# VectorE operations with at most one wide SBUF input, in a batched four-layer graph network

## The chip, the core and the metric

The kernel runs on one core of one Trainium2 chip. The metric is the device time of one execution in microseconds (us), the median of several runs. The core has five engines that run side by side and are ordered only by semaphores: TensorE (PE; its weight loads are listed as PEld), VectorE (DVE), ScalarE (ACT), GpSimd (POOL) and SyncE (SP, which here only issues DMAs). TensorE writes its results to PSUM, eight banks of 512 fp32 columns per partition; VectorE and ScalarE reach PSUM and SBUF, GpSimd only SBUF.

## The reference, cut to what matters

There are 128 graphs with 128 nodes and 256 features each. Every graph passes four residual layers; before each of them stands a layer norm with a ReLU.

```python
h = max(layernorm(x), 0); x = x + L0(h, adj)   # relu([h, (adj @ h) / deg] @ W.T)
h = max(layernorm(x), 0); x = x + L1(h, adj)   # attention over adj, two hops
h = max(layernorm(x), 0); x = x + L2(h, adj)   # two hypergraph convolutions
h = max(layernorm(x), 0); x = x + L3(h, adj)   # gated softmax over the nodes

# L1, the part that the change touches most
e = leaky_relu(sj[:, None, :] + si[:, :, None] + ab[0], 0.2)
alpha = A * exp(e)
transition = alpha / (sum(alpha, -1) + 1e-12)
for k in range(3):
    H = H + Xk @ Wk[k] + bk[k]
    Xk = transition @ Xk
```

Layer 2 uses two columns per graph that the change also touches: `d_inv`, one over a node's sum of hyperedge weights (0 where that sum is not positive), and `rho`, that sum's companion times `d_inv`. Layer 3 ends with a softmax over the nodes; `p_col` holds its probabilities as a column.

## The kernel before, in words

A graph's 128 nodes lie on the 128 partitions, so a [128, 256] tile is one graph's features. The kernel is a software pipeline over the graphs. Each engine runs a loop of steps (`run_steps`), and in step `t` it goes through a hand-written table of pairs (piece, back) in the order of the table: the piece is run for graph `t - back`. So all engines work on several graphs in each step, and the order of instructions on an engine is that table, repeated for each step. Nothing else sets the order. Between engines there are only semaphores: each piece waits until the count of its inputs has come to `g.n + 1` and raises its own. Tiles that are needed over several steps have 4 slots or 2 slots.

Matrix products with weights are made in three passes: the input is copied to a rounded `_hi` tile by ScalarE, VectorE subtracts it to get the `_lo` tile, and TensorE multiplies hi by hi, hi by lo and lo by hi (`by_weight`, all through L907). These are most of TensorE's instructions.

The attention of layer 1 for one graph passes four engines. TensorE spreads the scores into bank B1 (`l1_spread`, L995). ScalarE makes `z_lin` (L547) and its exponential `z_exp` (L549). VectorE multiplies by the adjacency and sums the rows in one instruction (`attention`, L802, output `alpha`), adds 1e-12 (L807), takes the reciprocal (L811) and scales `alpha` by it (`transition`, L815, output `trans`). TensorE transposes `trans` (`l1_transpose`, L1000), and ScalarE copies the result for the two hops. In TensorE's table the 12 wide products `l1_products10` and `l2_hidden` stand between the spread and this transpose.

GpSimd runs the small powers of the layer norms (`rstd`, L359, five per step), the shifts (L373), the scaled sums `s_rstd` for layer 2 (L388) and seven elementwise passes over 256 columns. SyncE issues the loads of the constants at the start, then per graph three loads and one store, each behind waits in its own queue.

In tables of rows below, `bank` is any PSUM bank, `h` any of h0 to h3, and `sh_hi`, `sh_lo` the split input of `l2_hidden`.

## Time and profile before

| | |
|---|---|
| Time, median of 3 runs | 1641.35 us (1640.29 to 1641.39) |
| Time of the profiled execution | 1640.56 us |
| Its span, first to last instruction | 1638.8 us |
| Mean granted TensorE clock | 0.991 of full speed |
| PE / DVE / ACT / POOL busy | 96% / 83% / 70% / 71% |
| Step length in the steady part | 12.3 us per graph |

The profile is of one execution on the chip. A busy share tells how long an engine had an instruction in flight; the ends of matmuls are modelled and overlap with the next one's start, so the distance between the starts of two matmuls is the better measure of TensorE's pace. In a timeline, the number in square brackets is the time for which the engine was idle before the instruction, and what released it. The first 60 us and the last 40 us or so are the filling and the draining of the pipeline; between them each step looks like the next.

### The profile page before, as it was taken

The numbers are of one execution on the slowest core, as the hardware profiler recorded it, in microseconds if no ns is written. First come the engines' busy times: TensorE is split into PE (matmuls) and PEld (weight loads), VectorE is DVE, ScalarE is ACT, GpSimd is POOL, SyncE is SP. The second block draws the span as 40 slices with busy tenths as digits, with TensorE's granted clock in tenths as the row PEclk, the third lists the DMA queues.
The fourth block names the chain that finished last, engine by engine and source line by source line (L and its number), as shares of the span: only waits on it lengthen the run. The fifth ranks groups of instructions, "written<-read, shape, count | busy, mean of one in ns | idle before, by whom it ended". The sixth has DMA issues, their size and how long they took to land.

```text
span 1638.8 us, 34227 instructions
## 1 busy us (share of the span) xinstructions
PE 1572.1 (96%) x9256; PEld 1341.2 (82%) x9256; DVE 1362.2 (83%) x5779; ACT 1145.4 (70%) x3211; POOL 1163.8 (71%) x2323
## 2 busy tenths in 40 slices
PE   5999999999999999999999999999999999999996
PEld 3788888888888888888888888888888888888885
DVE  3788888888888888888888888888888888888885
ACT  3677777777777777777777777777777777777763
POOL 2677777777777777777777777777777777777772
PEclk7999999999999999999999999999999999999998
DMA  4001111111111111101111111101101111110100
GB/s 133 27 30 39 31 30 39 31 30 38 33 30 36 33 30 36 34 30 34 36 30 33 37 30 33 37 30 32 38 30 32 38 30 31 40 30 30 36 11 16
DMA packets 78733, 56.81 MB, mean 35 GB/s; under 512 B 9168, under 2 KB 78160, under 8 KB 78544
## 3 DMA queue, kind: packets, MB, share of 16 engines
q1 hardware_dynamic: 78544, 54.63, 11.2%
q8 instruction: 77, 1.26, 0.3%
q14 instruction: 112, 0.92, 0.2%
HBM read 37.82 MB, written 16.78 MB: 33 GB/s over the span
## 4 chain that ended last, share of the span: by engine, by line
PE 72%; DVE 19%; issue 4%; ACT 4%; POOL 1%; SPq 0%; DMA 0%; DVEq 0%; POOLq 0%; ACTq 0%
PE bank L907 63%; DVE trans L815 6%; ACT sh_hi L564 3%; DVE stats L690 3%; PE bank L1000 2%; DVE alpha L802 2%; DVE inc_t L740 2%; PE bank L955 2%; PE bank L1044 2%; DVE d_inv L782 2%; PE bank L980 2%; DVE row_eps L807 1%; PE bank L1060 1%; DVE row_inv L811 1%; DVE e_inv L870 1%
## 5 line engine op out<-in xcount | busy, mean ns | idle before, releaser
L359 POOL TENSOR_TENSOR rstd<-mean_var,minus_half 128x1 f32<-128x1 f32 x640 | 353.8, 553 | 184.3 <-DVE mean_var L695 152.3
L488 ACT ACTIVATE h<-x,shift,rstd 128x256 f32<-128x256 f32 x384 | 228.0, 594 | 30.2 <-POOL shift L373 30.1
L690 DVE BATCH_NORM_STATS2 stats<-x 128x6 f32<-128x256 f32 x384 | 162.9, 424 | 39.0 <-POOL x L400 32.9
L907 PE MATMUL bank<-w_hi,h1t_hi 128*128 128x258 f32 (+1 forms) x512 | 184.6, 361 | 2.2 <-DVE h1t_lo L792 2.2
L907 PE MATMUL bank<-w_lo,h1t_hi 128*128 128x258 f32 (+1 forms) x512 | 173.1, 338 | 0.0
L907 PE MATMUL bank<-w_hi,h1t_lo 128*128 128x258 f32 (+1 forms) x512 | 172.7, 337 | 0.0
L400 POOL TENSOR_TENSOR x<-hop_max,x1b 128x256 f32<-128x256 f32 x128 | 95.0, 742 | 100.1 <-DVE hop_max L821 100.0
L907 PE MATMUL bank<-w_hi,sz_lo 128*128 128x256 f32 x512 | 143.6, 280 | 0.0
L907 PE MATMUL bank<-w_hi,sz_hi 128*128 128x256 f32 x512 | 143.5, 280 | 0.0
L907 PE MATMUL bank<-w_lo,sz_hi 128*128 128x256 f32 x512 | 143.3, 280 | 0.0
L412 POOL TENSOR_SCALAR base_r<-beta_w,rho 128x256 f32<-128x256 f32 x128 | 61.6, 482 | 109.9 <-DVE rho L787 109.6
L537 ACT ACTIVATE h1t_hi<-bank 128x256 fp32r<-128x256 f32 x128 | 49.3, 385 | 128.1 <-PE bank L980 128.1
L907 PE MATMUL bank<-s_rstd,r 128*128 128x128 f32 x1024 | 136.7, 277 | 0.0
L373 POOL TENSOR_SCALAR shift<-mean_var,rstd 128x1 f32<-128x1 f32 x384 | 102.8, 268 | 37.8
L907 PE MATMUL bank<-w_hi,h0t_hi 128*128 128x512 f32 x256 | 126.8, 495 | 2.0 <-DVE h0t_lo L733 2.0
L907 PEld LDWEIGHTS bank<-s_rstd,r 128*128 128x128 f32 x1024 | 125.9, 194 | 0.0
L907 PE MATMUL bank<-w_hi,h3t_hi 128*128 128x512 f32 x256 | 123.7, 483 | 0.9 <-DVE h3t_lo L847 0.9
L695 DVE BATCH_NORM_AGGREGATE mean_var<-stats 128x2 f32<-128x9 f32 x640 | 119.7, 187 | 0.4
L569 ACT ACTIVATE r<-r 128x512 f32<-128x512 f32 x128 | 80.8, 632 | 53.7 <-DVE r L831 53.6
L573 ACT ACTIVATE sz_hi<-bank 128x512 fp32r<-128x512 f32 x128 | 76.5, 598 | 59.5 <-PE bank L907 59.5
L815 DVE TENSOR_SCALAR trans<-alpha,row_inv 128x128 f32<-128x128 f32 x128 | 106.4, 832 | 0.0
L379 POOL TENSOR_TENSOR x<-agg_relu,x_in 128x256 f32<-128x256 f32 x128 | 101.7, 794 | 6.6 <-ACT agg_relu L525 6.6
(144 smaller groups left out, 5584.7 us busy)
## 6 DMA issues: line engine op xcount, KB each, us to landing
x_in<-x SPq DMA_DIRECT2D x128, 128.0 KB, 2.2
out<-y SPq DMA_DIRECT2D x128, 128.0 KB, 1.7
adj_t<-adj_tr SPq DMA_DIRECT2D x128, 64.0 KB, 1.8
adj_in<-adj SPq DMA_DIRECT2D x128, 64.0 KB, 1.9
w<-wk SPq DMA_DIRECT2D x3, 256.0 KB, 4.9
w<-w0t SPq DMA_DIRECT2D x2, 256.0 KB, 2.9
w<-w1t SPq DMA_DIRECT2D x1, 512.0 KB, 4.6
w_raw<-w2t SPq DMA_DIRECT2D x1, 512.0 KB, 4.7
```

What stands on the lines that cost most here:

```text
L359: pool.tensor_tensor(r, mean_var[n][:, g.s, 1:2], minus_half[:], ALU.pow)\
L373: pool.tensor_scalar(shift[n][:, g.s:g.s + 1], mean_var[n][:, g.s, 0:1], scale[:, g.s:g.s + 1], -1.0, ALU.mult, ALU.mult)\
L379: pool.tensor_tensor(x1[:, g.s, :], agg_relu[:, g.s2, :], x_in[:, g.s, :], ALU.add)\
L400: pool.tensor_tensor(x2[:, g.s, :], hop_max[:, g.s2, :], x1b[:, g.s2, :], ALU.add)\
L412: pool.tensor_scalar(base_r[:, g.s2, :], beta_w2[:], rho[:, g.s:g.s + 1], 1.0, ALU.mult, ALU.mult)\
L488: act.activation(dst, src, ACT.Relu, bias=shift[n][:, g.s:g.s + 1], scale=rstd[n][:, g.s:g.s + 1]).then_inc(done, 1)
L569: act.activation(r1[:, g.s2, :], r0[:], ACT.Relu).then_inc(r1_done, 1)
L573: act.activation(sz_hi[:], A2[:, 0:H], ACT.Copy).then_inc(sz_hi_done, 1)
L690: dve.bn_stats(stats[n][:, 0:6], src).then_inc(stats_done[n], 1)
L695: dve.bn_aggr(mean_var[n][:, g.s, :], stats[n][:]).then_inc(aggr_done[n], 1)
L815: dve.tensor_scalar(trans[:], alpha[:], row_inv[:], None, ALU.mult).then_inc(trans_done, 1)
L907: mm = pe.matmul(dst, a, b, start=start and i == 0, stop=stop and i == len(pairs) - 1, skip_group_check=not (start and stop))
```

## The change

Five kinds of edits.

1. Attention stays in PSUM. `z_exp` and `alpha` are no longer SBUF tiles: ScalarE writes the exponential to columns 256 to 383 of bank B1, VectorE's multiply reads it there (its other input, `adj_in`, is in SBUF) and writes its product to columns 128 to 255 of B1, and `transition` reads that.
2. Three VectorE operations on columns, `d_inv`, `rho` and `p_col`, take their second column as a per-partition scalar of a `tensor_scalar`.
3. `edge_lo_part`, a subtraction of 128x2 elements, moves from VectorE to GpSimd.
4. Two waits are added: `adjm` for `agg3_done` of the graph that used its slot before, and `hidden` for `dinv_done`.
5. The tables of all five engines are written in another order. Most of the difference is where a step begins (so `DEPTH` is 8 instead of 9, and many `back` numbers change by one). SyncE issues the loads of the constants in another order and stores after it loads.

```diff
-                act.activation(z_exp[:], z_lin[:], ACT.Exp).then_inc(exp_done, 1)
+                act.activation(B1[:, 2 * N:3 * N], z_lin[:], ACT.Exp).then_inc(exp_done, 1)
...
-                dve.tensor_tensor_reduce(alpha[:], z_exp[:], adj_in[:, g.s, :], 1.0, 0.0, ALU.mult,
+                dve.tensor_tensor_reduce(B1[:, N:2 * N], B1[:, 2 * N:3 * N], adj_in[:, g.s, :], 1.0, 0.0, ALU.mult,
                                          ALU.add, row_sum[:]).then_inc(alpha_done, 1)
...
-                dve.tensor_scalar(trans[:], alpha[:], row_inv[:], None, ALU.mult).then_inc(trans_done, 1)
+                dve.tensor_scalar(trans[:], B1[:, N:2 * N], row_inv[:], None, ALU.mult).then_inc(trans_done, 1)
...
-                dve.scalar_tensor_tensor(d_inv[:, g.s:g.s + 1], s_sums[:, g.s, N:N + 1], 0.0, d_rec[:, g.s2:g.s2 + 1],
-                                         ALU.is_gt, ALU.mult).then_inc(dinv_done, 1)
+                dve.tensor_scalar(d_inv[:, g.s:g.s + 1], s_sums[:, g.s, N:N + 1], 0.0, d_rec[:, g.s2:g.s2 + 1],
+                                  ALU.is_gt, ALU.mult).then_inc(dinv_done, 1)
...
-                dve.tensor_tensor(rho[:, g.s:g.s + 1], s_sums[:, g.s, N + 1:N + 2], d_inv[:, g.s:g.s + 1], ALU.mult)\
-                    .then_inc(d_done, 1)
+                dve.tensor_scalar(rho[:, g.s:g.s + 1], s_sums[:, g.s, N + 1:N + 2], d_inv[:, g.s:g.s + 1], None,
+                                  ALU.mult).then_inc(d_done, 1)
...
+                dve.wait_ge(dinv_done, g.n + 1)
                 dve.wait_ge(w1_done, g.n + 1)
...
-                dve.tensor_tensor(p_col[:], e_col[:], e_inv[:], ALU.mult).then_inc(p_done, 1)
+                dve.tensor_scalar(p_col[:], e_col[:], e_inv[:], None, ALU.mult).then_inc(p_done, 1)
...
+            def edge_lo_part(g):
+                pool.wait_ge(bhi_done, g.n + 1)
+                pool.tensor_tensor(edge[:, g.s2, LO + N:INV_LO + 1:INV_LO - LO - N], adj_t[:, g.s, 0:N + 1:N],
+                                  edge[:, g.s2, HI + N:INV_HI + 1:INV_HI - HI - N].bitcast(F32), ALU.subtract)\
+                    .then_inc(blo_done, 1)
...
+                wait(act, agg3_done, g.n - SLOTS + 1)
                 act.activation(adjm_t[:, g.s, :], adj_t[:, g.s, 0:N], ACT.Copy,
...
-                    (load_rows, 1), (store, 9), (load, 0)):
+                    (load_mask, 0), (load_hops, 0), (load_qk, 0), (load_v, 0), (load_rows, 5),
+                    (load_bias, 4), (load, 0), (store, 8)):
```

TensorE, in the middle of a step. Before, the transpose of `trans` (L1000) follows the last product of `l2_hidden`, then come the transposes of h0 (L955) and of h3 (L1044):

```order
L907 MATMUL bank<-w_hi,sh_lo 128x512
L1000 MATMUL bank<-ident,trans 128x128 [waits trans_done]
L955 MATMUL bank<-ident,h 128x128 [waits s_copied,h0_done]
L955 MATMUL bank<-ident,h 128x128
L1044 MATMUL bank<-ident,h 128x128 [waits e_row_done,h3_done]
L1044 MATMUL bank<-ident,h 128x128
```

and now:

```order
L907 MATMUL bank<-w_hi,sh_lo 128x512
L1044 MATMUL bank<-ident,h 128x128 [waits e_row_done,h3_done]
L1044 MATMUL bank<-ident,h 128x128
L1000 MATMUL bank<-ident,trans 128x128 [waits trans_done]
L955 MATMUL bank<-ident,h 128x128 [waits s_copied,h0_done]
L955 MATMUL bank<-ident,h 128x128
```

The two transposes of h3 stand ahead of the one of `trans`; further on `l3_aggregate` (not shown) has moved behind the transposes of h1 and the incidence product. The rest of TensorE's cycle is in the same order.

VectorE, from the low part of sh to `trans`. Before:

```order
L825 TENSOR_TENSOR sh_lo<-bank,sh_hi 128x256 [waits sh_hi_done]
L740 TENSOR_SCALAR inc_t,edge_size<-adj_t 128x128 [waits s_done,adj_t_loaded1]
L690 BN_STATS stats<-x_in 128x6 [waits x_loaded1,deg_done]
L802 ISA alpha,row_sum<-z_exp,adj_in 128x128 [waits exp_done]
L802 ISA row_sum 128x1
L807 TENSOR_SCALAR row_eps<-row_sum 128x1 [waits alpha_done]
L773 TENSOR_SCALAR d_max<-s_sums 128x1 [waits s_copied]
L870 RECIPROCAL e_inv<-e_sum 128x1 [waits e_row_done]
L811 RECIPROCAL row_inv<-row_eps 128x1 [waits row_eps_done]
L782 SCALAR_TENSOR_TENSOR d_inv<-s_sums,d_rec 128x1 [waits drec_done]
L815 TENSOR_SCALAR trans<-alpha,row_inv 128x128 [waits row_inv_done]
```

and now:

```order
L824 TENSOR_TENSOR sh_lo<-bank,sh_hi 128x256 [waits sh_hi_done]
L700 BN_AGGR mean_var<-stats 128x2 [waits stats_done0]
L767 TENSOR_TENSOR s_sums<-bank,s_hi 128x130 [waits s_hi_done]
L801 ISA bank,row_sum<-bank,adj_in 128x128 [waits exp_done]
L801 ISA row_sum 128x1
L806 TENSOR_SCALAR row_eps<-row_sum 128x1 [waits alpha_done]
L870 RECIPROCAL e_inv<-e_sum 128x1 [waits e_row_done]
L781 TENSOR_SCALAR d_inv<-s_sums,d_rec 128x1 [waits drec_done]
L810 RECIPROCAL row_inv<-row_eps 128x1 [waits row_eps_done]
L772 TENSOR_SCALAR d_max<-s_sums 128x1 [waits s_copied]
L814 TENSOR_SCALAR trans<-bank,row_inv 128x128 [waits row_inv_done]
```

The incidence compare and the statistics of `x_in` have left the place ahead of the attention multiply, and a mean and the sum `s_sums` stand there; `d_max` is behind `row_inv`, and `bank` stands for `z_exp` and `alpha`.

GpSimd, from the power of layer 3 to `s_rstd`. Before, `s_rstd` was made ahead of this piece, and the piece was:

```order
L359 TENSOR_TENSOR rstd<-mean_var,minus_half 128x1 [waits aggr_done4]
L388 TENSOR_SCALAR s_rstd<-s_sums,rstd 128x128 [waits sz_done,rstd_done4]
L365 TENSOR_SCALAR rstd_deg<-rstd,deg_max 128x1 [waits deg_clamped,rstd_done0]
L373 TENSOR_SCALAR shift<-mean_var,rstd_deg 128x1 [waits rstd_deg_done]
L359 TENSOR_TENSOR rstd<-mean_var,minus_half 128x1 [waits aggr_done3]
L373 TENSOR_SCALAR shift<-mean_var,rstd 128x1 [waits rstd_done3]
L395 TENSOR_TENSOR x1b<-x,bk_sum 128x256 [waits x1_done]
L379 TENSOR_TENSOR x<-agg_relu,x_in 128x256 [waits agg_relu_done]
```

and now:

```order
L357 TENSOR_TENSOR rstd<-mean_var,minus_half 128x1 [waits aggr_done3]
L377 TENSOR_TENSOR edge<-adj_t,edge 128x2 [waits bhi_done]
L371 TENSOR_SCALAR shift<-mean_var,rstd 128x1 [waits rstd_done3]
L383 TENSOR_TENSOR x<-agg_relu,x_in 128x256 [waits agg_relu_done]
L357 TENSOR_TENSOR rstd<-mean_var,minus_half 128x1 [waits aggr_done4]
L392 TENSOR_SCALAR s_rstd<-s_sums,rstd 128x128 [waits sz_done,rstd_done4]
```

`edge` has come in from VectorE, and the power of layer 4 (`rstd` behind `aggr_done4`) with `s_rstd` now stands behind the power and the shift of layer 3 and the sum of x1.

## Rows read from the trace of the kernel before

**Rows 1.** The page: span, busy time of TensorE, its granted clock in 40 slices.
```profile
span 1638.8 us, 34227 instructions
...
PE 1572.1 (96%) x9256; PEld 1341.2 (82%) x9256; DVE 1362.2 (83%) x5779; ACT 1145.4 (70%) x3211; POOL 1163.8 (71%) x2323
...
PEclk7999999999999999999999999999999999999998
```

**Rows 2.** The page: the chain that ended last, its shares by line.
```profile
PE bank L907 63%; DVE trans L815 6%; ACT sh_hi L564 3%; DVE stats L690 3%; PE bank L1000 2%; DVE alpha L802 2%; DVE inc_t L740 2%; PE bank L955 2%; PE bank L1044 2%; DVE d_inv L782 2%; PE bank L980 2%; DVE row_eps L807 1%; PE bank L1060 1%; DVE row_inv L811 1%; DVE e_inv L870 1%
```

**Rows 3.** Waits: who waited for whom; total us, times, longest us.
```profile
POOL rstd L359 <- DVE mean_var L695: 152.3, 133, 7.4
...
PE bank L1000 <- DVE trans L815: 29.5, 125, 0.5
```

**Rows 4.** Timeline of TensorE, one step: start us, us, instruction, idle before it.
```profile
809.60 0.61 PE L907 MATMUL bank<-s_sums,h 128*128 128x128 f32 x4
...
812.48 0.39 PE L907 MATMUL bank<-w_lo,sh_hi 128*128 128x512 f32 x1
812.71 0.39 PE L907 MATMUL bank<-w_hi,sh_lo 128*128 128x512 f32 x1
813.33 0.33 PE L1000 MATMUL bank<-ident,trans 128*128 128x128 f32 x1 [0.23 <-DVE trans L815]
813.49 0.38 PE L955 MATMUL bank<-ident,h 128*128 128x128 f32 x2
813.71 0.38 PE L1044 MATMUL bank<-ident,h 128*128 128x128 f32 x2
813.93 1.06 PE L907 MATMUL bank<-s_rstd,r 128*128 128x128 f32 x8
```

**Rows 5.** Timeline of VectorE, the same step.
```profile
810.66 0.42 DVE L825 TENSOR_TENSOR sh_lo<-bank,sh_hi 128x256 fp32r<-128x256 f32 x1 [0.30 <-ACT sh_hi L564]
...
811.54 0.35 DVE L802 CUSTOM_DVE_ANT_0 alpha<-z_exp,adj_in 128x128 f32<-128x128 f32 x1
...
812.07 0.15 DVE L870 RECIPROCAL e_inv<-e_sum 128x1 f32<-128x1 f32 x1
...
812.43 0.84 DVE L815 TENSOR_SCALAR trans<-alpha,row_inv 128x128 f32<-128x128 f32 x1
```

**Rows 6.** Timeline of GpSimd, the same step.
```profile
809.20 0.37 POOL L388 TENSOR_SCALAR s_rstd<-s_sums,rstd 128x128 f32<-128x128 f32 x1
...
810.13 0.55 POOL L359 TENSOR_TENSOR rstd<-mean_var,minus_half 128x1 f32<-128x1 f32 x1
810.78 0.27 POOL L373 TENSOR_SCALAR shift<-mean_var,rstd 128x1 f32<-128x1 f32 x1
...
811.70 0.80 POOL L379 TENSOR_TENSOR x<-agg_relu,x_in 128x256 f32<-128x256 f32 x1
812.45 0.74 POOL L418 TENSOR_TENSOR base_h<-x2b,h 128x256 f32<-128x256 f32 x1
```

**Rows 7.** Timeline of ScalarE, the same step.
```profile
810.92 0.31 ACT L549 ACTIVATE z_exp<-z_lin 128x128 f32<-128x128 f32 x1
...
811.66 0.59 ACT L488 ACTIVATE h<-x,shift,rstd 128x256 f32<-128x256 f32 x1
...
812.65 0.39 ACT L501 ACTIVATE adjm_t<-adj_t,mask_sb 128x128 f32<-128x128 f32 x1
```

**Rows 8.** One tile's instructions (trans): min/median/max ns.
```profile
L815 DVE TENSOR_SCALAR trans<-alpha,row_inv x128: 285/840/845, 43.0 to 1599.1; 128x128 f32<-128x128 f32 x128
```

**Rows 9.** One tile's instructions (neg_max): min/median/max ns.
```profile
L865 DVE TENSOR_REDUCE neg_max<-bank x128: 247/280/292, 83.3 to 1634.8; 128x1 f32<-128x128 f32 x128
```

**Rows 10.** One tile's instructions (rstd): min/median/max ns.
```profile
L359 POOL TENSOR_TENSOR rstd<-mean_var,minus_half x640: 542/549/1550, 23.0 to 1627.1; 128x1 f32<-128x1 f32 x160
```

**Rows 11.** Timeline of the start, all engines.
```profile
21.02 0.68 DVE L671 COPY w<-bank 128x512 f32<-128x512 f32 x1
...
25.59 0.60 ACT L494 ACTIVATE h<-x_in,shift,rstd_deg 128x256 f32<-128x256 f32 x1 [1.32 <-POOL shift L373]
```

More of the change, by code:

```diff
@@ L14 @@
 EPS = 1e-5
-DEPTH = 9
+DEPTH = 8
 class Graph:
@@ L163, in build @@
         z_lin = sb("z_lin", [P, N])
-        z_exp = sb("z_exp", [P, N])
-        alpha = sb("alpha", [P, N])
         row_sum = sb("row_sum", [P, 1])
@@ L427, in step @@
             def step(t, k):
-                for piece, back in ((base_x, 4), (rstd4, 5), (hidden_scale, 5), (degree_scale, 1),
-                    (shift0, 1), (rstd3, 6), (shift3, 6), (x1_bias, 3), (x1_sum, 2), (base_h2, 4),
-                    (base_beta, 4), (rstd1, 2), (shift1, 2), (rstd0, 0), (x2_sum, 3), (base_sum, 5),
-                    (rstd2, 3), (shift2, 3)):
+                for piece, back in ((rstd1, 3), (shift1, 3), (base_sum, 6), (x2_sum, 4), (degree_scale, 1),
+                    (shift0, 1), (rstd2, 4), (shift2, 4), (base_beta, 4), (base_x, 4), (rstd3, 6),
+                    (edge_lo_part, 1), (shift3, 6), (x1_sum, 2), (rstd4, 5), (hidden_scale, 5), (rstd0, 0),
+                    (base_h2, 4), (x1_bias, 3)):
                     if (g := in_flight(t, k, back, G)):
@@ L592, in step @@
             def step(t, k):
-                for piece, back in ((hi_w1, 0), (edge_columns, 0), (hi_k10, 0), (hi_gates, 0), (hi_mv, 0),
-                    (hi_k2u, 0), (hi_w2, 0), (h1_hi, 2), (gb_copy, 1), (norm2, 3), (s_hi_copy, 1),
-                    (g2s_copy, 2), (agg_scale, 1), (sh_hi_copy, 3), (scores, 2), (softmax, 6), (norm3, 5),
-                    (norm0, 0), (adjm, 2), (trans_copy, 2), (l0_copies, 0), (h3_hi, 5), (sz_hi_copy, 4),
-                    (q1_copy, 2), (hidden_relu, 3), (norm1, 1), (t_copy, 5), (edge_scale, 0)):
+                for piece, back in ((hi_gates, 0), (hi_k2u, 0), (edge_columns, 0), (hi_w2, 0), (hi_w1, 0),
+                    (hi_k10, 0), (hi_mv, 0), (norm1, 2), (hidden_relu, 4), (h1_hi, 2), (gb_copy, 1),
+                    (t_copy, 6), (norm0, 0), (s_hi_copy, 1), (norm2, 3), (g2s_copy, 2), (agg_scale, 1),
+                    (sh_hi_copy, 3), (scores, 2), (adjm, 2), (softmax, 6), (norm3, 5), (h3_hi, 5),
+                    (trans_copy, 2), (l0_copies, 0), (edge_scale, 0), (q1_copy, 2), (sz_hi_copy, 4)):
                     if (g := in_flight(t, k, back, G)):
@@ L758, in edge_hi_part @@
                     .then_inc(bhi_done, 1)
-            def edge_lo_part(g):
-                dve.wait_ge(bhi_done, g.n + 1)
-                dve.tensor_tensor(edge[:, g.s2, LO + N:INV_LO + 1:INV_LO - LO - N], adj_t[:, g.s, 0:N + 1:N],
-                                  edge[:, g.s2, HI + N:INV_HI + 1:INV_HI - HI - N].bitcast(F32), ALU.subtract)\
-                    .then_inc(blo_done, 1)
             def s_sum(g):
@@ L885, in step @@
             def step(t, k):
[L886 to L895 removed]
+                for piece, back in ((fill_scores, 0), (scale_mask, 0), (lo_k2u, 0), (scale_w2, 0),
+                    (lo_gates, 0), (degree_clamp, 1), (x2_relu, 5), (node_rho, 5), (sz_lo_part, 7),
+                    (lo_w1, 4), (stats2, 5), (edge_clamp, 2), (mean2, 5), (h1_lo, 4), (stats4, 6),
+                    (gate, 8), (lo_k10, 3), (edge_inv, 2), (gate_scale, 8), (lo_mv, 4), (x3_sum, 7),
+                    (degree_inv, 2), (mean4, 6), (stats3, 7), (stats0, 1), (edge_hi_part, 2), (si_add, 4),
+                    (mean3, 7), (row_max, 8), (sh_lo_part, 5), (mean0, 1), (s_sum, 3), (attention, 4),
+                    (attention_eps, 4), (softmax_inv, 8), (node_inv, 4), (attention_inv, 4),
+                    (node_clamp, 3), (fill_mv, 1), (transition, 4), (softmax_p, 8), (stats1, 3),
+                    (lo_w2, 1), (result, 8), (mean1, 3), (h3_lo, 7), (h0_lo, 2), (incidence, 1),
+                    (hidden, 5), (degree, 0), (node_rec, 3), (sum_bias, 2)):
                     if (g := in_flight(t, k, back, G)):
```

21 lines of the change are left out of this document (5 added, 16 removed).

## The prediction

> **What bounds the kernel now.** I read the page first: its busy shares and the clock over the span, then the chain that ended last, then the waits, and last one step of the timeline on each engine. The page shows TensorE busy for 1572.1 of 1638.8 us, and its granted clock at or near the upper level, 2.4 GHz, in all slices but the first [rows 1]. The chain runs through TensorE's products for 63% of the span, and its second largest share, 6%, is one VectorE instruction, `trans` at L815 [rows 2]. So TensorE sets the pace, and VectorE breaks into it at one place.
>
> The waits say where. TensorE's matmul of L1000, the transpose of `trans`, waited 125 times for `trans`, 29.5 us in all, so 0.236 us per step, and in a pipeline over 128 graphs that is nearly every step [rows 3]. That is idle time by the modelled ends of matmuls. What a step loses is larger and is read from starts: the last two products before the transpose start 0.23 us apart (812.48 and 812.71), the transpose starts 0.62 us after the last (813.33) [rows 4]. The loss is 0.62 - 0.23 = 0.39 us per step. The other way gives the same: 0.236 idle plus the 0.16 us by which a product's 0.39 us reach over its 0.23 us place makes 0.396. Times 125 that is 49 us. It is the only wait of TensorE that comes back in each step, so without it TensorE's own work would be the bound.
>
> Why is `trans` late? It is a 128x128 fp32 `tensor_scalar` with both ends in SBUF, and it takes 840 ns in the median, but 285 ns at its fastest [rows 8]. In the step shown it starts at 812.43 and ends at 813.27, 0.08 us after GpSimd's pass over 256 columns ends (812.45 + 0.74 = 813.19); the pass before that one ends at 812.50 [rows 5, 6]. It looks like an instruction that cannot run beside a GpSimd pass. The page "SBUF — State Buffer" of the Trainium skill, section "Who interferes with whom", says that VectorE shares one pair of SBUF ports with GpSimd, takes it in its two-port modes (a `tensor_scalar` from SBUF to SBUF can) or for the second of two SBUF inputs, and that the loser waits for the whole instruction. By that rule the trace agrees: the end of `trans` follows the end of the pass.
>
> **The change, part by part.**
>
> *`trans` reads PSUM.* It then takes between 247 ns, the fastest `neg_max`, and 840 ns, its time now, if the delay has another cause. `neg_max` is the nearest row, a VectorE instruction over 128 PSUM columns with a median of 280 ns, within 292 at the worst although GpSimd works beside it [rows 8, 9]. I take 0.28 us: 0.56 us less per step. A rule that speaks against the edit is in the skill's page "VectorE: DVE Perf Modes", section "Why PSUM operands drop a tier": an fp32 operation with a PSUM operand loses its double rate. The fastest `trans` now, 285 ns, may be at that double rate; the 64 columns more at the page's 0.96 GHz would make an estimated 0.35 us. By the one or the other the gain is 0.49 to 0.56 us, above the 0.39 us that are to be covered.
>
> *When `trans` can start.* Its place in the old order gives a start of 812.43 [rows 5]. Ahead of the attention multiply the compare and the 256 column statistics make room for a mean and one 130 column sum, shorter work, so 811.54 is the latest start for it; `z_exp` is there at 810.92 + 0.31 = 811.23 [rows 5, 7]. One thing moves the other way: ScalarE now runs `adjm` ahead of the softmax row that `e_inv` needs, and `e_inv` stands ahead of `trans`. That row is ready by 811.66 now, when ScalarE is already past it; with `adjm`'s 0.39 us it is ready by 812.05, and `e_inv` starts at 812.07 [rows 5, 7]. So `trans` ends by 812.43 + 0.28 = 812.71. TensorE needs it at 812.71 + 0.23 = 812.94 in the old order. In the new one the transposes of h3 are ahead of it and take 0.22 us (813.71 to 813.93) [rows 4], so 813.16. The slack is 0.23 us from the shorter `trans`, 0.45 us with the move. The wait goes, and the gain is all of it: 0.39 us a step, 49 us.
>
> *Alpha, `d_inv`, `rho`, `p_col`.* These are VectorE time behind or ahead of `trans`. With the wait gone VectorE is not the bound (it was busy for 83%, 1362 us, and gives more back), so I count them as 0; their cover is TensorE's 12 products while the attention runs. Both ends: nothing, and the 0.39 us of the wait that is counted above.
>
> *The transposes of h3 are earlier.* They wait for h3, which ScalarE now makes after `adjm`: start at most 811.66 + 0.39 = 812.05, end 812.64, against a place on TensorE at 812.94. 0.3 us remain [rows 4, 7]. Cost 0; in the old order the slack was 1.46 us, so this cover has become thin.
>
> *`edge_lo_part` on GpSimd, and `s_rstd` late.* This is the riskier part. No row shows a GpSimd add of two columns. The nearest are its column instructions: 0.27 us for a shift, 0.549 us for a power in the median and 1.55 us for a power at the worst [rows 6, 10]. I take 0.3 us (it is a plain subtraction, as cheap as a shift) and keep 0.27 and 1.55 as ends. Queued behind it in GpSimd are shift 3, the sum of x1, the power of layer 4 and `s_rstd`, for which TensorE waits at the product with r. Before, `s_rstd` was made at 809.20, 4.7 us ahead of its use at 813.93 [rows 4, 6]. Now, counted from TensorE's start of `l2_smooth` (809.60 = 0): the power of layer 3 starts at 0.53 now and, with the statistics of `x_in` ahead of its mean on VectorE, at about 0.7. Then 0.65 (power and handoff, 810.13 to 810.78), the new 0.3, shift 0.23, sum 0.75 (811.70 to 812.45), power and handoff 0.65, `s_rstd` 0.37: ready at 3.65 [rows 6]. TensorE uses it at 813.93 - 809.60 - 0.39 = 3.94. Slack 0.3 us, cost 0. From 0.6 us for `edge_lo_part` on, each further tenth costs TensorE a tenth. GpSimd as a whole has room: it waits 152.3 us for means alone [rows 3] and gets at most 128 x 0.3 = 38 us more.
>
> *The added waits, l3_aggregate's new place, SyncE.* `adjm`'s wait is for an aggregate of the step before; `dinv_done` is raised earlier in the same VectorE step. Behind `adjm` on ScalarE stand the softmax and h3, behind `hidden` the sum deg and `hop_max`; none is held. `l3_aggregate` behind the transposes of h1 changes no count of work. SyncE's store now follows the load, so the load of `x_in` waits behind the result; its data are used a whole step later. Together 0.
>
> *Filling and draining.* Ahead of the first statistics VectorE no longer copies the fused weights (0.68 us), so the first h0, now at 25.59, comes some 0.7 us earlier [rows 11]. The weights' low parts and the biases are moved between early steps by SyncE and VectorE and can give or cost a few us. I take -1, ends -3 and +4.
>
> **Sum.** Span 1638.8 - 49 - 1 = 1588.8 us. The profiled execution took 1640.56, 1.8 more than its span, and the median of the runs, 1641.35, is 0.8 above that execution: 1588.8 + 1.8 + 0.8 = 1591.4 us. That is 3.0% faster.
>
> **Rivals.**
>
> *A new, smaller wait.* The two slacks of 0.3 us are sums over rows of another order, and one may be short by 0.45. With `edge_lo_part` at 0.75 us, `s_rstd` comes 0.15 us late in each step: 125 x 0.15 = 19 us are lost, 1610 us. For it: two slacks went from 1.46 and 4.7 us to 0.3. Against it: durations on GpSimd hardly vary (542 and 549 ns are minimum and median of 640 powers [rows 10]), and the start I took for the chain is the late one.
>
> *No change.* The delay of `trans` follows it into PSUM (it would wait on VectorE's own pipeline or on its scalar `row_inv`, not on GpSimd) and takes 0.84 us again. Against it stands the 285 ns row. The move alone would then still give 0.22 of 0.39 us: 125 x 0.22 = 27 us, 1614 us. For a time within 0.2% of 1641, that would have to meet a late `s_rstd` as well, 0.2 us per step.
>
> *Slower: GpSimd becomes the one that is waited for.* `edge_lo_part` costs as much as the slowest power, 1.55 us, in each step (it writes a rounded type in two places 130 columns apart, which no GpSimd row shows). Then `s_rstd` is ready at 3.65 + 1.25 = 4.9, 0.96 us after its place. The step gets longer by 0.96 - 0.39 = 0.57 us: 125 x 0.57 = 71 us, 1641 + 71 = 1712 us. It decides for slower from 1.0 us on (0.3 + 0.3 + 0.39). For it: that form has no row. Against it: the 1.55 us stand at the very start, all steady powers take a third of that.
>
> **How the numbers follow.** Forecast, all of the wait gone: 0.72. A partly filled gain, 1600 to 1616 us, `trans` unchanged included: 0.16. Within 0.2% of now: 0.04. Slower: 0.08. What the measurement of this kernel can tell from no change is about 0.2%, 3 us, so faster is 0.72 + 0.16 = 0.88. The range reaches from 1587 (the start's gain of 3 us and a bit of the VectorE time at the end) to 1614, the rivals with a part of the gain; with the tails of the first case it leaves out less than 2 in 10. The forecast's own range is 1587 to 1597.
>
> **What would show it.** In the profile after: `trans` and the multiply near 0.28 us each, `d_inv` well under its time now; no row of TensorE waiting for `trans`; steps 11.9 instead of 12.3 us; the transpose of `trans` 0.22 us after the first of h3. Wrong if TensorE waits in each step for h3 (ScalarE), for `s_rstd` (GpSimd) or for `sh_lo`; if `trans` stays above 0.5 us; if `edge` on GpSimd takes over 0.6 us; or if the first steady step starts more than 4 us later than now.

## The result and the profile after

| | before | after |
|---|---|---|
| median, us | 1641.03 (4 runs, 1640.29 to 1641.39) | 1580.29 (4 runs, 1578.15 to 1580.92) |
| span of the profiled execution, us | 1638.8 | 1579.1 |
| TensorE busy | 96% | 98% |
| VectorE busy, us | 1362.2 | 1291.2 |
| `trans`, median ns | 840 | 351 |
| one steady step, us | 12.32 | 11.87 |

The ratio is 0.9628, with a 95% interval of 0.9611 to 0.9645. The changed kernel is 3.7% faster; 3.0% was forecast, and the time lies 11 us below the forecast and 7 us below the low end of its range.

The page of the changed kernel first, its busy row and its granted clock, which answer to [rows 1], and the chain that ended last, which answers to [rows 2]:

```profile
span 1579.1 us, 34478 instructions
...
PE 1544.9 (98%) x9256; PEld 1354.5 (86%) x9256; DVE 1291.2 (82%) x5651; ACT 1107.9 (70%) x3211; POOL 1168.1 (74%) x2451
...
PEclk7999999999999999999999999999999999999998
...
PE 97%; DVE 1%; ACT 0%; issue 0%; POOL 0%; DMA 0%; SPq 0%; POOLq 0%; DVEq 0%; ACTq 0%
```

The VectorE instruction `trans`, 6% of the chain before, is gone from it. TensorE has 97% of the chain. Its busy time fell by 27 us with the same 9256 matmuls: 125 times 0.16 us, by which a product no longer reaches into a wait [rows 4], are 20, and a transpose shorter by 56 ns (below) makes the other 7.

One step of the changed kernel, around the transpose of `trans`, on TensorE (start us, us, instruction); it answers to [rows 4]:

```profile
806.79 0.39 PE L907 MATMUL bank<-w_hi,sh_lo 128*128 128x512 f32 x1
807.02 0.38 PE L1044 MATMUL bank<-ident,h 128*128 128x128 f32 x2
807.24 0.27 PE L1000 MATMUL bank<-ident,trans 128*128 128x128 f32 x1
807.35 0.38 PE L955 MATMUL bank<-ident,h 128*128 128x128 f32 x2
807.57 0.39 PE L907 MATMUL bank<-s_rstd,r 128*128 128x128 f32 x2
```

Read the starts. From the last product to the first product with `s_rstd` are 807.57 - 806.79 = 0.78 us; the same instructions took 813.93 - 812.71 = 1.22 us before [rows 4]. That is 0.44 us per step, and no row waits any more. VectorE and GpSimd in the same step, which answer to [rows 5, 6]:

```profile
805.35 0.29 DVE L801 CUSTOM_DVE_ANT_0 bank<-bank,adj_in 128x128 f32<-128x128 f32 x1
...
805.99 0.16 DVE L870 RECIPROCAL e_inv<-e_sum 128x1 f32<-128x1 f32 x1
...
806.37 0.35 DVE L814 TENSOR_SCALAR trans<-bank,row_inv 128x128 f32<-128x128 f32 x1
```
```profile
805.18 0.74 POOL L383 TENSOR_TENSOR x<-agg_relu,x_in 128x256 f32<-128x256 f32 x1
805.87 0.55 POOL L357 TENSOR_TENSOR rstd<-mean_var,minus_half 128x1 f32<-128x1 f32 x1
806.52 0.37 POOL L392 TENSOR_SCALAR s_rstd<-s_sums,rstd 128x128 f32<-128x128 f32 x1
```

`trans` ends at 806.37 + 0.35 = 806.72 and TensorE takes it at 807.24: 0.52 us of slack. The multiply at L801 runs in 0.29 us beside GpSimd's pass of 0.74 us. `s_rstd` is there at 806.89, 0.68 us ahead of its use at 807.57.

**Where the 59.7 us of span went.** The starts of L1000 cut both executions into the same pieces:

| stretch | before, us | after, us | difference |
|---|---|---|---|
| start to the first L1000 | 43.33 | 41.34 | -1.99 |
| first to fourth | 30.94 | 30.11 | -0.83 |
| fourth to 127th, 123 steps | 1514.91 (12.316 each) | 1459.66 (11.867 each) | -55.25 |
| last step | 10.86 | 10.76 | -0.10 |
| last L1000 to the end | 38.76 | 37.23 | -1.53 |

So 55 of 60 us are 0.449 us in each of 123 steady steps. The wait for `trans` [rows 3, 4] is gone, and TensorE's own work is now the step.

### The profile page after: what moved, and what is told of

The parts are those of the page before. It is cut to its first block, busy times and chain, and to the rows that moved or that the text cites. A ratio compares the mean times of both kernels' runs of the same rounds, so it can differ in the third digit from the quotient of the medians.

```text
span 1579.1 us, 34478 instructions
## 1 busy us (share of the span) xinstructions
PE 1544.9 (98%) x9256; PEld 1354.5 (86%) x9256; DVE 1291.2 (82%) x5651; ACT 1107.9 (70%) x3211; POOL 1168.1 (74%) x2451
## 4 chain that ended last, share of the span: by engine, by line
PE 97%; DVE 1%; ACT 0%; issue 0%; POOL 0%; DMA 0%; SPq 0%; POOLq 0%; DVEq 0%; ACTq 0%
PE bank L907 89%; PE bank L1044 2%; PE bank L980 2%; PE bank L955 2%; PE bank L1060 1%; PE bank L995 1%; PE bank L1000 1%; DVE stats L695 0%; DMA ab_sb<-ab 0%; SPq L264 0%; POOL rstd L357 0%; POOL x L404 0%; DVE w L669 0%; DVE h1t_lo L791 0%; DVE mean_var L700 0%
## 5 line engine op out<-in xcount | busy, mean ns | idle before, releaser
L492 ACT ACTIVATE h<-x,shift,rstd 128x256 f32<-128x256 f32 x384 | 231.3, 602 | 6.5 <-POOL shift L371 6.4
L695 DVE BATCH_NORM_STATS2 stats<-x 128x6 f32<-128x256 f32 x384 | 157.7, 411 | 20.2 <-POOL x L404 1.5
L907 PE MATMUL bank<-w_hi,sz_hi 128*128 128x256 f32 x512 | 166.8, 326 | 0.9 <-DVE sz_lo L836 0.9
L820 DVE TENSOR_TENSOR hop_max<-bank,bk_neg 128x256 f32<-128x256 f32 x128 | 54.4, 425 | 120.7 <-PE bank L907 120.7
L585 ACT ACTIVATE h3t_hi<-bank 128x256 fp32r<-128x256 f32 x128 | 49.0, 383 | 104.3 <-PE bank L1044 104.3
L907 PEld LDWEIGHTS bank<-w_hi,h1t_lo 128*128 128x128 f32 x512 | 97.2, 190 | 11.3
L907 PEld LDWEIGHTS bank<-w_hi,h1t_hi 128*128 128x128 f32 x512 | 96.9, 189 | 8.7 <-DVE h1t_lo L791 2.0
L907 PEld LDWEIGHTS bank<-w_lo,h1t_hi 128*128 128x128 f32 x512 | 97.5, 190 | 5.6
```

Source lines behind the costliest of these rows:

```text
L492: act.activation(dst, src, ACT.Relu, bias=shift[n][:, g.s:g.s + 1], scale=rstd[n][:, g.s:g.s + 1]).then_inc(done, 1)
L585: act.activation(h3t_hi[:], A3[:, 0:F], ACT.Copy).then_inc(h3_hi_done, 1)
L695: dve.bn_stats(stats[n][:, 0:6], src).then_inc(stats_done[n], 1)
L820: dve.tensor_tensor(hop_max[:, g.s2, :], A1[:, F:2 * F], bk_neg[:], ALU.max).then_inc(hop_max_done, 1)
L907: mm = pe.matmul(dst, a, b, start=start and i == 0, stop=stop and i == len(pairs) - 1, skip_group_check=not (start and stop))
```

## The experiments

Theory A: `trans` was late because its form (a `tensor_scalar` from SBUF to SBUF) could not run beside GpSimd's pass `base_h`; whatever ends that meeting gives the whole gain. Theory B: `trans` takes its 0.84 us for a reason of its own. The rivals: that only reading PSUM helps; that the new order of pieces makes the gain; that the column edits do.

**`trans` stays in SBUF, in another form.** From the kernel before:

```diff
-                dve.tensor_scalar(trans[:], alpha[:], row_inv[:], None, ALU.mult).then_inc(trans_done, 1)
+                dve.tensor_scalar(trans[:], alpha[:], row_inv[:], None, ALU.mult, ALU.add,
+                                  accum_out=trans_sum[:]).then_inc(trans_done, 1)
```

> The kernel before, in which only transition is another form: the tensor_scalar also writes its row sum (a value that nothing reads), with alpha, z_exp and trans still in SBUF. Theory A (trans is slow because its SBUF-to-SBUF form has to share something with GpSimd's passes, and the accumulating form does not): trans takes about 0.28 to 0.35 us like the incidence compare (277 ns), plus one read of the accumulator, ends near 812.8 in the old step against a place at 812.94, so TensorE's wait goes and the time falls by 50 to 57 us, to 1585 to 1591 us. Theory B (it is the place of the operand, and only PSUM helps): trans stays at 0.84 us and the time at 1641 us.

Measured: 1582.41 us, ratio 0.9641 (0.9627 to 0.9656), steps of 11.84 us. The tile `trans` (min/median/max ns), and the two engines where they meet:

```profile
L816 DVE TENSOR_SCALAR_CACHE_REDUCE trans<-alpha,row_inv x128: 330/333/347, 45.1 to 1542.2; 128x128 f32<-128x128 f32 x128
```
```profile
809.45 0.74 POOL L419 TENSOR_TENSOR base_h<-x2b,h 128x256 f32<-128x256 f32 x1
...
809.43 0.34 DVE L816 TENSOR_SCALAR_CACHE_REDUCE trans<-alpha,row_inv 128x128 f32<-128x128 f32 x1
```

The same operands at the same place beside the same pass take 0.34 us and not 0.84. PSUM isn't needed; the form is what meets GpSimd. The Trainium skill, page "SBUF — State Buffer", section "Who interferes with whom", says just this of `tensor_scalar`: it can enter a mode that takes the ports it shares with GpSimd, but not in the form that also writes out its accumulator. The trace agrees: 333 ns beside the pass, against 840 ns [rows 8].

**Only exp and alpha into PSUM, the old order.** The multiply reads and writes bank B1 as in the change; its lines are left out here.

```diff
-                act.activation(z_exp[:], z_lin[:], ACT.Exp).then_inc(exp_done, 1)
+                act.activation(B1[:, 2 * N:3 * N], z_lin[:], ACT.Exp).then_inc(exp_done, 1)
...
-                dve.tensor_scalar(trans[:], alpha[:], row_inv[:], None, ALU.mult).then_inc(trans_done, 1)
+                dve.tensor_scalar(trans[:], B1[:, N:2 * N], row_inv[:], None, ALU.mult).then_inc(trans_done, 1)
```

> The kernel before with the exponential and alpha in bank B1 and nothing else changed; order, columns and the edge sums are as before. If the shorter trans alone does it: trans 0.35 us, end 812.43 + 0.35 = 812.78 or earlier, 0.16 us ahead of TensorE's place, no wait of L1000, step 11.87 us, time 56 us less, about 1585 us. If the new order is needed too: TensorE still waits for trans and the time is 1600 us or more.

Measured: 1585.07 us, ratio 0.9657 (0.9643 to 0.9672), `trans` 339 ns, steps of 11.87 us. This edit alone gives the steady gain. Its first L1000 comes at 45.29 us, 4 us after the changed kernel's, and its drain (from the last L1000 to the end) is 1.7 us longer; the difference to the changed kernel is in these two.

**Only the order of the changed kernel.** From it, exp and alpha are put back into SBUF; its column forms and GpSimd's edge subtraction stay (they are undone in a run below). The lines of the multiply are left out:

```diff
-                act.activation(B1[:, 2 * N:3 * N], z_lin[:], ACT.Exp).then_inc(exp_done, 1)
+                act.activation(z_exp[:], z_lin[:], ACT.Exp).then_inc(exp_done, 1)
...
-                dve.tensor_scalar(trans[:], B1[:, N:2 * N], row_inv[:], None, ALU.mult).then_inc(trans_done, 1)
+                dve.tensor_scalar(trans[:], alpha[:], row_inv[:], None, ALU.mult).then_inc(trans_done, 1)
```

> The changed kernel with the exponential and alpha back in SBUF: new order, column forms, edge sums on GpSimd, but the slow form of trans. If trans is again held up by whatever GpSimd runs at that time (here the sum of x1 and then a power, 1.3 us in all): trans ends when a GpSimd instruction ends, up to 0.5 us later than in the changed kernel, and the slack of 0.5 us there nearly covers it: 1580 to 1590 us. If trans takes its full 0.84 us from the same start it ends 0.5 us later, 807.2 against the place at 807.24: about no wait, 1580 to 1583 us. If order gives nothing: 1641 us.

Measured: 1581.67 us, ratio 0.9642 (0.9626 to 0.9658), steps of 11.87 us. So the order gives it too, without any form changed at the attention. The tiles `alpha` and `trans`, and then VectorE and GpSimd in one step:

```profile
L803 DVE CUSTOM_DVE_ANT_0 alpha<-z_exp,adj_in x128: 280/702/848, 38.8 to 1539.1; 128x128 f32<-128x128 f32 x128
L816 DVE TENSOR_SCALAR trans<-alpha,row_inv x128: 286/288/768, 39.6 to 1540.1; 128x128 f32<-128x128 f32 x128
```
```profile
816.32 0.70 DVE L803 CUSTOM_DVE_ANT_0 alpha<-z_exp,adj_in 128x128 f32<-128x128 f32 x1
...
816.14 0.74 POOL L385 TENSOR_TENSOR x<-agg_relu,x_in 128x256 f32<-128x256 f32 x1
...
817.50 0.29 DVE L816 TENSOR_SCALAR trans<-alpha,row_inv 128x128 f32<-128x128 f32 x1
...
817.53 0.42 POOL L394 TENSOR_SCALAR s_rstd<-s_sums,rstd 128x128 f32<-128x128 f32 x1
```

The new order has moved the meeting, not removed it: now the multiply (two SBUF inputs) is held by the sum of x1, 0.70 instead of 0.35 us. The 0.35 us fit into the slack. `trans`, in its old form, takes 0.29 us: it still meets a GpSimd instruction, `s_rstd`, but starts 0.03 us ahead of it, and here it is `s_rstd` that is longer, 0.42 instead of 0.37 us [rows 6].

**GpSimd as the cause, by itself.** Twice the kernel before, with VectorE untouched. First the pass narrowed to 8 columns; this kernel leaves the second layer's h2 out of the base sum, and so out of its output, with the number and the order of its instructions as before:

```diff
-                pool.tensor_tensor(base_h[:, g.s2, :], x2b[:, g.s2, :], h2[:, g.s, :], ALU.add)\
+                pool.tensor_tensor(base_h[:, g.s2, 0:8], x2b[:, g.s2, 0:8], h2[:, g.s, 0:8], ALU.add)\
...
-                pool.tensor_tensor(base[:, g.s, :], base_h[:, g.s2, :], base_r[:, g.s2, :], ALU.add)\
+                pool.tensor_tensor(base[:, g.s, :], x2b[:, g.s2, :], base_r[:, g.s2, :], ALU.add)\
```

> The kernel before, in which GpSimd's pass base_h (256 columns, 0.74 us, beside trans in each step) covers 8 columns only and the second layer's h2 is left out of the base sum (so that part of the output is missing); everything else, its number of instructions and their order too, stays. Theory A (trans, SBUF to SBUF, cannot run beside a GpSimd pass): trans falls from 840 to about 285 ns (at most 360, since the tail of the sum of x1 still reaches 0.07 us into it), TensorE no longer waits at L1000, the step falls from 12.32 to about 11.87 us, time about 1585 us. Theory B (trans is slow for a reason of its own, as the order of VectorE or its scalar operand): trans stays at 840 ns and the time at 1641.

Measured: 1584.92 us, ratio 0.9664 (0.9649 to 0.9678), `trans` 304 ns in the median, steps of 11.87 us. Then the pass in full, at another place in GpSimd's order:

```diff
-                    (shift0, 1), (rstd3, 6), (shift3, 6), (x1_bias, 3), (x1_sum, 2), (base_h2, 4),
-                    (base_beta, 4), (rstd1, 2), (shift1, 2), (rstd0, 0), (x2_sum, 3), (base_sum, 5),
+                    (shift0, 1), (rstd3, 6), (shift3, 6), (x1_bias, 3), (x1_sum, 2), (base_beta, 4),
+                    (rstd1, 2), (shift1, 2), (rstd0, 0), (base_h2, 4), (x2_sum, 3), (base_sum, 5),
```

> The kernel before with one piece of GpSimd's order moved: base_h goes from beside trans to the place behind the power of layer 0, where GpSimd waited 0.75 us for hop_max. Nothing else changes. Theory A: trans falls to about 285 ns and the wait of L1000 goes, time 1585 us, if GpSimd's later work is not late; the rival there is a new wait: base_h (0.74 us) pushes the sum of x2 back by up to 0.1 us and VectorE's instructions beside its new place (two SBUF inputs or SBUF to SBUF) grow instead, time between 1590 and 1620. Theory B: 1641.

Measured: 1587.48 us, ratio 0.9675 (0.9659 to 0.9691), steps of 11.87 us. The tile `trans`, and GpSimd and VectorE where they met before:

```profile
L815 DVE TENSOR_SCALAR trans<-alpha,row_inv x128: 273/275/834, 45.8 to 1547.5; 128x128 f32<-128x128 f32 x128
```
```profile
812.09 0.78 POOL L379 TENSOR_TENSOR x<-agg_relu,x_in 128x256 f32<-128x256 f32 x1
813.88 0.48 POOL L412 TENSOR_SCALAR base_r<-beta_w,rho 128x256 f32<-128x256 f32 x1 [1.00 <-DVE rho L787]
...
812.82 0.28 DVE L815 TENSOR_SCALAR trans<-alpha,row_inv 128x128 f32<-128x128 f32 x1
```

One piece moved, no instruction changed, and 54 us are gone. GpSimd's pass is what held `trans`: this is shown, not argued. The new wait that the expectation named as rival did not come: the pass fits where GpSimd waited 100 us for `hop_max` (6.9 us now). The step fell from 12.316 to 11.873, so the wait of L1000 was worth 0.443 us per step. The kernel stays 7 us behind the changed one, most of it at the ends: its first L1000 is at 46.17 us.

**Only the transposes of h3 ahead of that of `trans`.** From the kernel before:

```diff
-                    (l2_hidden, 3), (l1_transpose, 2), (l0_transposes, 0), (h3_transposes, 5),
+                    (l2_hidden, 3), (h3_transposes, 5), (l1_transpose, 2), (l0_transposes, 0),
```

> The kernel before with one move on TensorE: the transposes of h3 ahead of the one of trans. Trans stays slow (0.84 us), so TensorE still waits, but 0.22 us of work is done in that time. The loss per step as the prediction sized it, 0.39 us, would leave 0.17 us; as the trace after shows it, 0.45 us, it would leave 0.23 us. Either way the step gets 0.22 us shorter, 125 x 0.22 = 28 us, 1613 us. If the missing 0.05 us per step belong to the order of the transposes and not to the wait, the step gets 0.27 us shorter, 1607 us.

Measured: 1633.19 us, ratio 0.9953 (0.9938 to 0.9967). Both times expected (1613 and 1607 us) were missed by 20 us or more: the work moved ahead of the late operand gives 8 us, not 28. Waits of this kernel, and TensorE behind the transpose:

```profile
PEld bank L907 <- DVE h3t_lo L847: 35.8, 126, 1.2
...
PEld bank L1000 <- DVE trans L815: 31.4, 126, 0.7
```
```profile
811.91 0.33 PE L1000 MATMUL bank<-ident,trans 128*128 128x128 f32 x1
...
813.18 0.60 PE L907 MATMUL bank<-g2s,trans_t 128*128 128x256 f32 x2
813.66 0.50 PE L907 MATMUL bank<-w_hi,h3t_hi 128*128 128x512 f32 x1
```

A new wait, 126 times, for `h3t_lo`. ScalarE copies `trans_t`, h0 and only then h3, in an order that the edit left alone; so h3's low part still comes as late after `trans` as before, and TensorE, 0.22 us earlier, waits for it. A late operand with a chain of followers isn't hidden by filling one gap on TensorE: the gap reappears at the next follower.

**Columns and edge sums back.** In the changed kernel, `d_inv`, `rho`, `p_col` in their old forms and the edge subtraction on VectorE:

```diff
-                dve.tensor_scalar(p_col[:], e_col[:], e_inv[:], None, ALU.mult).then_inc(p_done, 1)
+                dve.tensor_tensor(p_col[:], e_col[:], e_inv[:], ALU.mult).then_inc(p_done, 1)
...
-                    (edge_lo_part, 1), (shift3, 6), (x1_sum, 2), (rstd4, 5), (hidden_scale, 5), (rstd0, 0),
+                    (shift3, 6), (x1_sum, 2), (rstd4, 5), (hidden_scale, 5), (rstd0, 0),
```

> The changed kernel with the three column operations in their old forms and the low edge sums back on VectorE. Prediction's step: both are worth 0. The trace after even shows rho and p_col slower than before (204 and 205 ns against 153 and 127). Expected: the same time within 0.2%, 1577 to 1583 us. If the columns or the edge sums carry a part of the gain: TensorE waits for trans or sh_lo, 1590 us or more.

Measured: 1580.92 us, ratio 0.9635 (0.9621 to 0.9648), steps of 11.87 us, first L1000 at 41.26. The changed kernel has 1580.29 us: no worth of these parts of the change can be measured.

**The start.** First the constants loaded in nearly the changed kernel's order, in the kernel before:

```diff
-                for piece, back in ((load_gates, 0), (load_mask, 0), (load_scores, 0), (load_w1, 0),
-                    (load_bias, 0), (load_w2, 0), (load_hops, 0), (load_qk, 0), (load_v, 0),
-                    (load_rows, 1), (store, 9), (load, 0)):
+                for piece, back in ((load_gates, 0), (load_scores, 0), (load_w2, 0), (load_w1, 0),
+                    (load_mask, 0), (load_hops, 0), (load_qk, 0), (load_v, 0), (load_rows, 1),
+                    (load_bias, 1), (store, 9), (load, 0)):
```

> The kernel before with the constants loaded in nearly the changed kernel's order (scores, w2, w1, mask, hops ahead of qk and v; rows and biases one step later than the rest); the store's place is the old one. Theory: TensorE's first products wait for the score loads, so they and the beta product start 1.3 to 1.7 us earlier, and with them the first h0 (25.59 now, then about 24). If the gain of 2 us at the start comes from there: first transpose of trans near 41.7 instead of 43.3, time 1 to 2 us less, 1639.5 us. If it comes from the order of VectorE's one-time work instead: no change, 1641 us.

Measured: 1639.46 us, ratio 0.9984 (0.9975 to 0.9993). The first L1000 is at 43.38 us, as before: the order of the loads, as far as it is tried here, doesn't bring the 2 us of the start. The interval stays just below 1, and where the 0.16% are I could not find. Then, from the changed kernel, the first graph loaded behind the gate weights and the one-time preparation of the other weights put off by up to 5 steps (two of the changed lines of five tables):

```diff
-                for piece, back in ((load_gates, 0), (load_scores, 0), (load_w2, 0), (load_w1, 0),
+                for piece, back in ((load_gates, 0), (load, 0), (load_scores, 0), (load_hops, 0),
...
-                    (lo_w2, 1), (result, 8), (mean1, 3), (h3_lo, 7), (h0_lo, 2), (incidence, 1),
+                    (lo_w2, 6), (result, 8), (mean1, 3), (h3_lo, 7), (h0_lo, 2), (incidence, 1),
```

> The changed kernel with the one-time work put off: SyncE loads the first graph right behind the gate weights, and the preparation of the other weights (products of the scores, beta and the fused weights, high and low parts) is spread over the first six steps. Theory: TensorE sets the pace only once the pipeline is full; the first transposes start at 23.3 us because VectorE prepares weights ahead of graph 0. Put off, they start at about 10 us; of the 13 us some come back as waits for the later constants. Time 4 to 12 us less, 1568 to 1576 us. Rival: the loads set the start (1.0 DMA share up to 20 us), all is given back, 1580 us.

Measured: 1586.64 us, ratio 0.9668 (0.9655 to 0.9681), so slower than the changed kernel and than both times expected. TensorE stood still for 5.72 us ahead of the second graph's first transposes, and VectorE waited for data (a timeline row, then a row of the waits):

```profile
24.41 0.66 PE L955 MATMUL bank<-ident,h 128*128 128x128 f32 x2 [5.72 <-DVE s_sums L767]
```
```profile
DVE deg L723 <- DMA adj_in<-adj: 16.0, 3, 5.9
```

The first gates start at 14.53 us instead of 25.00, but the first L1000 at 41.13 (changed: 41.34) and the second at 54.93 (changed: 51.13): what was put off came due in the first steps.

**Order and accumulate form together.** The kernel with the order alone, alpha in SBUF, and

```diff
-                dve.tensor_scalar(trans[:], alpha[:], row_inv[:], None, ALU.mult).then_inc(trans_done, 1)
+                dve.tensor_scalar(trans[:], alpha[:], row_inv[:], None, ALU.mult, ALU.add,
+                                  accum_out=trans_sum[:]).then_inc(trans_done, 1)
```

> The changed kernel with exp, alpha and trans back in SBUF, trans in the accumulate form. All of the gain is that TensorE never waits for trans, by whatever means: then this comes out as the changed kernel, 1580 to 1582 us, trans at 330 ns. If reading PSUM had a worth of its own (fewer SBUF inputs beside GpSimd's passes), alpha here would be long beside the sum of x1 (702 ns in the run with the order alone) and the time would be above the changed kernel's by more than 2 us.

Measured: 1576.73 us (1575.88 to 1577.02), ratio 0.9612 (0.9598 to 0.9626), steps of 11.835 us. Alpha was long (702 ns), and yet the time was not above the changed kernel's but 3.6 us below it: both things expected were missed. Next is the changed kernel with its `trans` from PSUM in that form, beside the changed kernel again, to tell whether the form itself is worth something:

```diff
-                dve.tensor_scalar(trans[:], B1[:, N:2 * N], row_inv[:], None, ALU.mult).then_inc(trans_done, 1)
+                dve.tensor_scalar(trans[:], B1[:, N:2 * N], row_inv[:], None, ALU.mult, ALU.add,
+                                  accum_out=trans_sum[:]).then_inc(trans_done, 1)
```

> The changed kernel with trans in the accumulate form, alpha still in PSUM. Both earlier kernels with the accumulate form had steps of 11.84 us, six without it 11.87 us. Theory C (the accumulate form itself is worth the 0.03 us per step): steps of 11.84 us, time about 1576.5 us, 123 x 0.03 = 4 us below the changed kernel. Theory D (it is worth something only together with alpha in SBUF, or the two kernels shared it by chance): steps of 11.87 us and 1580 us.

Measured: 1576.47 us (1575.89 to 1577.04), ratio 0.9612 (0.9598 to 0.9625), steps of 11.835 us, first L1000 at 40.34.

> The changed kernel, unaltered, on the same chip as the run with the accumulate form. It should give a ratio of 0.963 and steps of 11.87 us again. If it gives 1577 us and 11.84 us steps, the 3.5 us between it and the kernel with the accumulate form in SBUF belong to the chip or the day and not to the kernel.

Measured: 1581.19 us (1578.34 to 1581.33), ratio 0.9635 (0.9622 to 0.9648), steps of 11.867 us, first L1000 at 41.69. Theory C holds: the accumulate form, from SBUF or from PSUM, gives 0.032 us per step, 4 us in 123 steps, and the two kernels that have it with the new order are the fastest of all. It isn't that `trans` is shorter; it takes the same 351 ns:

```profile
L815 DVE TENSOR_SCALAR_CACHE_REDUCE trans<-bank,row_inv x128: 349/351/353, 39.9 to 1536.1; 128x128 f32<-128x128 f32 x128
```

Set beside each other over 25 steps, the starts within a step agree to 0.01 us up to the products with sz, fall apart by about 0.015 us over those 12 products, and by about as much again over the last products with sh ahead of the transposes. Why these products start a little closer stays open.

## Why the prediction was right and wrong

**Right: what the wait was.** The late `trans` held TensorE in each step, and the reason given, a form that cannot run beside GpSimd's pass, is shown by three kernels that change only one side of it (the form on VectorE; the width, then the place of the pass on GpSimd). All end at 11.84 to 11.87 us per step, as forecast ("steps 11.9"). The wait went wholly; no smaller one took its place.

**Wrong: the loss per step.** The step "The loss is 0.62 - 0.23 = 0.39 us per step. ... Times 125 that is 49 us" was too small by 7 us: the term measured 0.449 us in each of 123 steps, 56 us with the first and last ones. The distance up to the start of the late transpose was right, 0.39. But the stall also costs behind it. Before, the next matmul starts 813.49 - 813.33 = 0.16 us after the transpose [rows 4]; now 807.35 - 807.24 = 0.11 us. The tile's matmul row says the same in durations, before and after:

```profile
L1000 PE MATMUL bank<-ident,trans x128: 327/328/333, 43.3 to 1600.0; 128*128 128x128 f32 x128
```
```profile
L1000 PE MATMUL bank<-ident,trans x128: 271/272/273, 41.3 to 1541.9; 128*128 128x128 f32 x128
```

A stalled transpose is 56 ns longer: 0.39 + 0.05 = 0.44 us. That this belongs to the stall, and not to the new neighbours, is shown by the kernel in which only `base_h` moved and TensorE's order is the old one. Over 70 steady steps the start of L1000 came 0.39 us closer to the product ahead of it, the next transpose 0.056 us closer to L1000, and all other distances together changed by less than 0.01 us. With the transposes of h3 ahead and the stall left in place, L1000 still took 328 ns. The rows for it were there: 0.16 us from the transpose of `trans` to the next, against 0.22 us for two transposes of h3 together [rows 4]. The cross-check of 0.396 us counted the same stretch by another route and so could not find it. It also took the end of the loss for the start of the waiting instruction; it ends where the order runs at its usual distances again.

**Wrong: filling and draining.** -1 was taken with ends -3 and +4; the start gave 1.99 and the drain 1.53, together -3.5, beyond the end. The reason given for the start (0.68 us of one copy) was too small: the first h0 came at 22.63 instead of 25.59 [rows 11]. The seven kernels with the old order have their first L1000 at 43.3 to 46.3 us, the changed one and the four with its order at 40.3 to 41.7, so the start goes with the order of the tables, and not with that of the loads alone (43.38). That it is the one-time work in them is argued and not shown; which piece isn't settled, nor why kernels of one order differ by up to 3 us. In the new order the granted clock up to the first L1000 goes with a part of this: it is 0.87 in the three traces that come there at 40.3 to 40.4 us, and 0.75 in the three at 41.3 to 41.7. It does not sort the traces of the old order.

The drain doesn't follow the order strictly: the kernel with the order alone drains in 38.73 us, the changed one in 37.23, and the one with the narrow pass, in the old order, in 36.1. The drain goes with the granted clock. Three stretches of 5 us near the end (busy us of PE, PEld, DVE, ACT, POOL, then the granted clock as a share of 2.4 GHz, DMA share and GB/s), first with the order alone, then changed:

```profile
1550.97:1555.97 5.00, 5.00 (x23) 4.38 (x22) 2.29 (x4) 1.89 (x4) 0.98 (x2) 0.69 0.08 26
1555.97:1560.97 5.00, 2.21 (x17) 1.78 (x17) 2.90 (x12) 1.46 (x5) 2.10 (x5) 0.99 0.01 3
1560.97:1565.97 5.00, 5.00 (x24) 4.48 (x24) 1.68 (x5) 1.14 (x3) 0.28 (x1) 0.67 0.08 26
```
```profile
1551.87:1556.87 5.00, 4.96 (x33) 4.28 (x31) 3.10 (x7) 2.00 (x4) 0.96 (x2) 1.00 0.09 30
1556.87:1561.87 5.00, 2.21 (x11) 1.85 (x10) 2.59 (x9) 1.62 (x5) 2.38 (x5) 0.81 0.08 26
1561.87:1566.87 5.00, 4.35 (x24) 3.64 (x22) 2.03 (x6) 0.98 (x2) 0.00 (x0) 0.84 0.00 0
```

A share between 0.5 and 1 is a stretch that ran partly at the lower level, 1.2 GHz. With the order alone that is in the two stretches in which TensorE is busy all the time (0.69 and 0.67). In the changed kernel the clock stays up through the first busy stretch and falls in the one between (0.81) and the next (0.84). Ahead of each fall TensorE had been partly idle: it was busy for 3.58 of the 5 us up to 1551.01 in the one, for 2.21 of the 5 us up to 1560.00 in the other. The kernel before has the first pattern, with 0.70, 0.98 and 0.67 from 10 to 25 us after its last L1000, and 38.76 us. The mean granted clock over the drain sorts all 14 traces: 0.93 with 36.1 us (the narrow pass), 0.88 with 37.1 to 37.4 us (five, all of the new order), 0.81 to 0.85 with 38.1 to 39.0 us (eight, two of them of the new order). So the 1.5 us of the drain go with the clock, and as kernels of one order fall into both groups, they are not a sure part of the change. Between the ends, from the fourth L1000 to the 127th, the granted clock is 1.00 in all 14 traces, so the steps are compared at one clock.

**The other sum terms.** The time around the span and up to the median was forecast at +2.6 us and is 1580.29 - 1579.1 = +1.2. With 7.2 us of the wait and 2.5 us of the ends that makes the 11.1 us.

**`trans` from PSUM.** I took 0.28 us from `neg_max` [rows 9]; it takes 0.35 (339 ns in the old order). The estimate worked out from the Trainium skill's page "VectorE: DVE Perf Modes", section "Why PSUM operands drop a tier", was 0.35 us, and the trace agrees: 350 to 352 ns. The bounds held, and it cost nothing, since the slack took it: 0.52 us, against the 0.45 forecast with the shorter `trans`.

**The thin covers.** h3 and `s_rstd` were each to be there 0.3 us ahead of their use. Both covers held, with 0.39 us and 0.68 us in the step shown. The edge subtraction on GpSimd takes 193 to 198 ns, below the 0.27 us taken as the lower bound from a shift. So the rival with GpSimd as the one waited for had a price (1.55 us) eight times what the instruction costs.

**Columns.** Costed at 0, and worth 0 (the run with them undone). But not for the reason of being shorter: only `d_inv` became shorter (195 ns, from 306); `rho` takes 204 ns where it took 153, `p_col` 205 where it took 127.

**The range.** Its low end held 3 us for the ends and a bit of VectorE's time, and nothing for the main term. It would have had to lie 7 us lower, 14% of the 49 us: a term read from one step, up to the waiting instruction alone, deserved that much.

## What to carry to other kernels

To price a wait, take the distance between two instructions that run at their usual pace ahead of and behind it, in the step as it is, and subtract the distance that the same instructions have elsewhere without a stall: a stall can cost on its far side too. When an instruction's maximum is three times its minimum, look at what GpSimd does at that time; moving one pass of GpSimd gave 54 of the 61 us, without a change to any instruction. Moving work of TensorE into the gap gave 8, since the late operand's followers stayed late.
